# Relational graph layer: two edge chunks per PSUM bank and per ring addition, with waits carried by neighbouring instructions

## Chip, cores and metric

The kernel runs on one core of a Trainium2 chip. The metric is the device time of the whole launch in microseconds. Three runs of the kernel before gave 2538.44, 2532.08 and 2529.57 us, a median of 2532.08 us.

## The reference

There are 12500 nodes with 256 features and 212500 edges, sorted by destination. Each edge has one of 8 relation types.

```python
h = relu(layernorm(x))
hx = einsum('ni,rio->rno', h, weight)              # 8 relations
agg = segment_sum(hx[edge_type, src], dst)          # over 212500 edges
out = x + agg * 0.5**0.5 + h_bias + (h @ loop_weight) * 0.5**0.5
```

The sum over the edges and the product with the weight commute. The kernel first sums the rows of h per destination node and relation, and multiplies the sums with the 8 weight matrices afterwards.

## The kernel before

**First stage.** The nodes are normalised in 13 groups, and h, scaled and split into a high and a low fp16 half, is written to a table in HBM (one row of 1 KB per node). Edge preparation runs beside it: for each edge its place, `type * W + (node - first node of its chunk)`, is put in `slot`.

**Main stage.** The edges are cut into 1661 chunks of 128, and the chunks into 98 steps of K = 17 (the last has 12). A step stands for one tile of 128 nodes. In each chunk the destinations may lie at most W = 16 nodes apart, and with 8 relations that makes 128 columns. Per chunk:

- GpSimd (POOL in the profile) issues an indirect DMA (line 379) that gathers the 128 source rows into one of NB = 20 buffers. Before every fourth gather it waits on `summed` until the buffers of the next four are read. The last chunk of each of the first 96 steps is "raw": its rows of x were gathered in advance (line 368) and are normalised in fp32 on chip.
- TensorE (PE) multiplies the gathered rows (the weights operand) with a one-hot matrix (the moving operand, 128 columns): four fp16 matmuls, two halves of the features by high and low part (line 866), or fp32 matmuls for a raw chunk (line 862). The result, 128 features by 2 x 128 columns, goes into one of NSUM = 6 PSUM banks. The last matmul increments `summed`. Before its first matmul a chunk waits for its one-hot, its rows (`landed`) and its bank (`added`, line 859); the last of these is a wait that stands by itself in the queue.
- VectorE (DVE) waits on `summed` (line 717) and on its own last addition (line 719), adds the bank of 256 columns into a ring in SBUF (line 721), at an offset read into a register (line 707, one load for four chunks), and then makes the one-hot of the chunk one step further on (line 657; for a raw chunk line 654). The ring holds the sums of four tiles, plus W columns of spill that are merged every fourth step (line 676).

**The tile product.** When all chunks up to the end of step t+1 are added, ScalarE (ACT) copies tile t out of the ring into `stage` (line 472) and clears its place (line 474). In step t+2 TensorE turns the tile's own rows (line 796, after the fourth chunk, k = 3) and works the 18 fp32 products of 256 columns in between the chunks from k = 5 on (lines 827 and 832): two behind each of the chunks 5 to 10, one behind each of 11 to 16. A product appears in the profile as two matmuls. In step t+3 VectorE scales the product and adds x and the bias (lines 683 and 686), and SyncE stores it.

Engines only meet at semaphores, and every queue is worked in the order written in the code: `tensor_step` for TensorE, `vector_step` for VectorE, `gather` for GpSimd, `stage_tile` for ScalarE. After the last step come 32 products for the last two tiles (line 820). If an edge list doesn't fit the windows, another branch (`general_*`) is taken; it isn't taken here.

## Time and profile before

| | |
|---|---|
| median of three runs | 2532.08 us |
| profiled execution, its own time | 2533.4 us |
| its span, first to last instruction | 2531.7 us |
| mean granted clock of TensorE | 0.813 |
| PE busy | 1652.0 us (65%) |
| POOL busy | 1574.8 us (62%) |
| DVE busy | 1200.2 us (47%) |
| ACT busy | 527.3 us (21%) |

The span is the time from the first to the last instruction on the engines. A share of busy time alone doesn't say what bounds the kernel: no engine is busy for more than two thirds of the span. The first 199 us are the first stage; the rest is the main stage, in which a step takes about 23.4 us. The granted clock is the share of 2.4 GHz at which TensorE was let run; 0.50 is 1.2 GHz.

### The profile page before, as it was taken

To read this page: it belongs to the slowest core of one execution; us is meant where nothing else is said; L and a number is where in the kernel's file an instruction comes from. 1 tells how busy PE (TensorE), PEld (TensorE's weight loads), DVE (VectorE), ACT (ScalarE), POOL (GpSimd) and SP (SyncE) were. 2 spreads that over 40 slices of the span, in tenths; PEclk is the share of its full clock that TensorE was granted. 3 is DMA by queue.
4 is the path that set the end of the run, shared out by engine and by line. 5 is a ranking of instruction groups with operands and counts; after the bars stand their busy time and mean duration, and the time that the engine had idled before them with its cause. 6 is when DMAs were issued, how large, how long until landed. Compare 5 with 4: busy or idle time off the path is not lost. (4 is left out here: it accounts for less than half of the span.)

```text
span 2531.7 us, 33850 instructions
## 1 busy us (share of the span) xinstructions
PE 1652.0 (65%) x10566; PEld 1277.3 (50%) x10566; DVE 1200.2 (47%) x4138; ACT 527.3 (21%) x525; POOL 1574.8 (62%) x1669
## 2 busy tenths in 40 slices
PE   0002676777777777767677677777766766776777
PEld 0001555555555555555555555555555555555556
DVE  4273454454444444454454454544544544444443
ACT  3161121121111111121121121121221221211111
POOL 7705666666666666666666666666666666666662
PEclk9999777887887787787778778778878877877878
DMA  7554333333333333333333333333333333333332
GB/s 280 171 195 137 99 109 110 101 110 107 106 107 107 110 102 109 110 101 109 110 100 111 107 107 107 108 109 102 109 111 100 111 109 102 109 107 108 106 107 59
DMA packets 129118, 289.93 MB, mean 115 GB/s; under 512 B 31934, under 2 KB 71866, under 8 KB 125870
## 3 DMA queue, kind: packets, MB, share of 16 engines
q0 software_dynamic: 79728, 217.82, 29.0%
q1 hardware_dynamic: 47378, 57.13, 7.0%
q10 hardware_dynamic: 1836, 12.80, 1.2%
q8 instruction: 91, 1.49, 0.2%
q14 instruction: 85, 0.70, 0.1%
HBM read 262.02 MB, written 25.60 MB: 114 GB/s over the span
## 5 line engine op out<-in xcount | busy, mean ns | idle before, releaser
L379 POOL DMA_INDIRECT rows<-h_table,src_i x1565 | 1481.2, 946 | 887.2 <-issue 489.0
L721 DVE TENSOR_TENSOR room<-room,psum 128x256 f32 x1661 | 699.0, 421 | 1201.1 <-PE psum L866 719.2
L827 PE MATMUL psum<-w_sb,room 128*128 128x256 f32 x3072 | 1081.8, 471 | 172.1 <-ACT room L472 80.6
L866 PE MATMUL psum<-onehot,rows 128*128 128x128 f16 x6260 | 718.9, 247 | 511.1 <-issue 259.3
L866 PEld LDWEIGHTS psum<-onehot,rows 128*128 128x128 f16 x6260 | 533.7, 111 | 776.6 <-issue 625.1
L827 PEld LDWEIGHTS psum<-w_sb,room 128*128 128x128 f32 x3072 | 626.0, 232 | 271.5 <-issue 114.0
L472 ACT COPY room<-room 128x2048 f32<-128x2048 f32 x96 | 182.2, 1898 | 1703.5 <-DVE room L721 1703.5
L657 DVE TENSOR_SCALAR onehot<-lane,base_i 128x128 f16<-128x128 f16 x1565 | 397.7, 255 | 1.8 <-issue 1.8
L474 ACT COPY room<-zeros 128x2048 f32<-128x2048 f32 x96 | 182.3, 1899 | 3.1
L910 PE MATMUL psum<-unfit_p,ones 128*1 128x4 f32 x2 | 0.2, 166 | 188.1 <-DVE room L584 188.1
L832 PE MATMUL psum<-w_sb,own_hT 128*128 128x256 f32 x384 | 119.7, 394 | 0.0
L368 POOL DMA_INDIRECT raw<-x,src_i x96 | 92.6, 965 | 31.2 <-issue 28.9
L910 PEld LDWEIGHTS psum<-unfit_p,ones 128*1 128x1 f32 x2 | 0.1, 80 | 188.1 <-issue 188.1
L862 PEld LDWEIGHTS psum<-raw_onehot,raw 128*128 128x128 f32 x384 | 57.7, 194 | 12.3 <-issue 7.8
L862 PE MATMUL psum<-raw_onehot,raw 128*128 128x128 f32 x384 | 60.2, 280 | 4.8 <-DVE room L721 4.6
L796 PE MATMUL psum<-ident,own 128*128 128x128 f16 x392 | 60.2, 306 | 0.0
L832 PEld LDWEIGHTS psum<-w_sb,own_hT 128*128 128x128 f32 x384 | 58.2, 191 | 0.1
L445 ACT ACTIVATE psum<-room,shift,rstd 128x256 f32<-128x256 f32 (+1 forms) x98 | 49.1, 552 | 35.3 <-remote 25.7
L462 ACT ACTIVATE raw<-raw,shift,rstd 128x256 f32<-128x256 f32 x96 | 48.5, 587 | 15.2 <-DVE shift L577 14.0
L425 ACT ACTIVATE std<-mv,eps 128x8 f32<-128x8 f32 (+1 forms) x25 | 7.5, 301 | 193.0 <-DVE mv L549 140.1
L683 DVE SCALAR_TENSOR_TENSOR result<-psum,own_x 128x256 f32<-128x256 f32 x98 | 40.9, 417 | 14.3 <-PE psum L820 13.8
L796 PEld LDWEIGHTS psum<-ident,own 128*128 128x128 f16 x392 | 44.3, 145 | 0.1
(49 smaller groups left out, 340.4 us busy)
## 6 DMA issues: line engine op xcount, KB each, us to landing
rows<-h_table,src_i POOLq DMA_INDIRECT x1565
own<-h_table SPq DMA_DIRECT2D x97, 128.0 KB
own_x<-x SPq DMA_DIRECT2D x97, 128.0 KB
out<-result SPq DMA_DIRECT2D x97, 128.0 KB
room<-x SPq DMA_DIRECT2D x12, 1024.0 KB
h_table<-room ACTq DMA_DIRECT2D x12, 1024.0 KB
w_sb<-weight SPq DMA_DIRECT2D x2, 1024.0 KB
raw<-x,src_i POOLq DMA_INDIRECT x96
```

The costliest lines, as they stand in the source:

```text
L368: nc.gpsimd.indirect_dma_start(out=raw[:, r, :], out_offset=None, in_=x[:, :], in_offset=bass.IndirectOffsetOnAxis(ap=src_i[:, c:c + 1], a ...
L379: nc.gpsimd.indirect_dma_start(out=rows[:, q % NB, :], out_offset=None, in_=table[:, :], in_offset=bass.IndirectOffsetOnAxis(ap=src_i[:, c ...
L445: last = nc.scalar.activation(hp[0:n, b, j, :], xg[0:n, i % XB, j, :], ACT.Relu, bias=shift[0:n, b, j:j + 1], scale=rstd[0:n, b, j:j + 1])
L472: nc.scalar.copy(stage[:, :, :], ring[:, :, ring_slot(t):ring_slot(t) + P]).then_inc(staged, 1)
L474: nc.scalar.copy(ring[:, :, ring_slot(t):ring_slot(t) + P], zeros[:, :].unsqueeze(1).broadcast_to([P, HR, P])).then_inc(cleared, 1)
L657: nc.vector.tensor_scalar(onehot[:, c % K, :], lane[:, :], slot[:, c:c + 1], None, ALU.is_equal).then_inc(onehot_ready, 1)
L721: nc.vector.tensor_tensor(window, window, sum_of(c).rearrange("p (a w) -> p a w", w=W), ALU.add).then_inc(added, 1)
L796: last = nc.tensor.matmul(ps_hT[:, h * P:(h + 1) * P], own[:, b, part * D + h * P:part * D + (h + 1) * P], ident[:, :], start=(part == 0), ...
L827: nc.tensor.matmul(ps_out[:, 0:D], stage[:, m, :], w_sb[:, h, r, :], start=(m == 0), stop=False)
L832: last = nc.tensor.matmul(ps_out[:, 0:D], own_hT[:, h, :], w_sb[:, h, R, :], start=False, stop=(h == H - 1))
L862: last = nc.tensor.matmul(sum_of(c)[:, h * P:(h + 1) * P], raw[:, s, h * P:(h + 1) * P], raw_onehot[:, :], start=True, stop=True)
L866: last = nc.tensor.matmul(sum_of(c)[:, h * P:(h + 1) * P], rows[:, q % NB, part * D + h * P:part * D + (h + 1) * P], onehot[:, k, :], star ...
```

## The change

- W goes from 16 to 24, so a one-hot has RW = 192 columns and is written for 16 chunks ahead (OH) where it was 17.
- Two neighbouring chunks (a pair) are measured from the first node of the pair and summed into one PSUM bank, 384 columns wide. There are 831 pairs. `summed` and `added` count pairs.
- VectorE adds a pair into the ring at once. Its offsets are loaded once per 17 pairs.
- The waits on `added`, `onehot_ready` and `hT_copied` in TensorE's queue are moved from the front of a chunk to the second, third and fourth matmul of the pair's last chunk. The bank that they wait for is that of the next pair. On VectorE, the waits on `x_landed`, `stored` and its own `added` are placed ahead of the addition's neighbours, the two one-hots.
- The statistics of raw rows are made two rows at a time in four pairs.

```diff
-    W = P // R
+    W = 24
+    RW = R * W
+    PAIRS = -(-E_CHUNKS // 2)
+    OH = 16
-        onehot = sb("onehot", [P, K, P], fp16)
+        onehot = sb("onehot", [P, OH, RW], fp16)
...
-                    pool.wait_ge(summed, gathered[q - NB + NB_STEP - 1] + 1)
+                    pool.wait_ge(summed, gathered[q - NB + NB_STEP - 1] // 2 + 1)
...
-                    dve.wait_ge(summed, c + 1)
-                    if c > 0:
-                        dve.wait_ge(added, c)
-                    window = ring[:, :, bass.ds(offs[k % 4], W)]
-                    nc.vector.tensor_tensor(window, window, sum_of(c).rearrange("p (a w) -> p a w", w=W),
+                    dve.wait_ge(summed, u + 1)
+                    window = ring[:, :, bass.ds(ring_offsets[u % K], W)]
+                    nc.vector.tensor_tensor(window, window, sum_of(u).rearrange("p (a w) -> p a w", w=W),
                                             ALU.add).then_inc(added, 1)
-                    if c + K < E_CHUNKS:
-                        make_onehot(c + K)
-                    if k == 1 and s > 2:
-                        finish_tile(s - 3)
+                    if k == 0 and t >= 0:
+                        dve.wait_ge(x_landed[t % 2], 16 * (t // 2 + 1))
+                    if k == 1 and t >= 2:
+                        dve.wait_ge(stored[t % 2], 16 * (t // 2))
+                    if 2 * u + OH < E_CHUNKS:
+                        make_onehot(2 * u + OH)
+                    dve.wait_ge(added, u + 1)
+                    if 2 * u + 1 + OH < E_CHUNKS:
+                        make_onehot(2 * u + 1 + OH)
+                    if k == 1 and t >= 0:
+                        scale_product(t, P, t % 2, ps_out)
...
+            def gathered_chunk(u, c, turned):
+                q, first, final = gather_of[c], c == 2 * u, c == chunks_of(u)[-1]
+                pe.wait_ge(landed[q % NB], 16 * (q // NB + 1))
+                for i in range(2 * H):
+                    h, part = i // 2, i % 2
+                    if final and i == 1 and u % 2 == 1 and u + 1 < PAIRS:
+                        pe.wait_ge(onehot_ready, gathers_before(min(2 * u + 6, E_CHUNKS)))
+                    if final and i == 2 and turned > 0:
+                        pe.wait_ge(hT_copied, turned)
+                    if final and i == 3 and NSUM <= u + 1 < PAIRS:
+                        pe.wait_ge(added, u + 2 - NSUM)
+                    last = nc.tensor.matmul(sum_of(u)[:, h * RW:(h + 1) * RW],
+                                            rows[:, q % NB, part * D + h * P:part * D + (h + 1) * P],
+                                            onehot[:, c % OH, :], start=first and i == 0, stop=final and i == 2 * H - 1)
+                return last
...
-                    for a, b in ONEHOT_GROUPS:
-                        if k == a:
-                            pe.wait_ge(onehot_ready, gathers_before(min(K * s + b, E_CHUNKS)))
-                    if is_raw(c):
-                        pe.wait_ge(s_norm, LN_GROUPS + 2 + s // G)
-                        pe.wait_ge(raw_onehot_ready, s + 1)
-                    else:
-                        q = gather_of[c]
-                        pe.wait_ge(landed[q % NB], 16 * (q // NB + 1))
-                    if c >= NSUM:
-                        pe.wait_ge(added, c - NSUM + 1)
+                    last = (raw_chunk if is_raw(c) else gathered_chunk)(u, c, turned)
+                    if c == chunks_of(u)[-1]:
+                        last.then_inc(summed, 1)
```

## Rows read from the trace of the kernel before

**Rows 1.** Span and mean granted clock of the core.
```profile
core 0: 2531.7 us, clock 0.813
```

**Rows 2.** Instruction groups by form: line, engine, shapes, count; busy us, mean ns; idle before.
```profile
L379 POOL DMA_INDIRECT rows<-h_table,src_i x1565 | 1481.2, 946 | 887.2 <-issue 489.0 <-PE psum L866 209.5 <-remote 188.7
L721 DVE TENSOR_TENSOR room<-room,psum 128x256 f32 x1661 | 699.0, 421 | 1201.1 <-PE psum L866 719.2 <-remote 279.9 <-PE psum L862 124.6
L657 DVE TENSOR_SCALAR onehot<-lane,base_i 128x128 f16<-128x128 f16 x1565 | 397.7, 255 | 1.8 <-issue 1.8
L584 DVE TENSOR_TENSOR room<-psum,room 128x2048 f16<-128x2048 f32 x12 | 27.4, 2285 | 2.9 <-ACT room L451 2.8
L472 ACT COPY room<-room 128x2048 f32<-128x2048 f32 x96 | 182.2, 1898 | 1703.5 <-DVE room L721 1703.5
```

**Rows 3.** Waits of the whole span: waiter, released by: us in total, times, longest.
```profile
DVE room L721 <- PE psum L866: 719.2, 336, 8.1
DVE room L721 <- remote: 279.9, 131, 5.1
PE psum L866 <- DVE room L721: 229.4, 136, 5.3
POOL rows L379 <- PE psum L866: 209.5, 102, 2.2
POOL rows L379 <- remote: 188.7, 100, 4.3
```

**Rows 4.** Timeline of one step: start, length, engine, line, count, idle before it.
```profile
1201.40 0.61 PE L862 MATMUL psum<-raw_onehot,raw 128*128 128x128 f32 x4
...
1207.23 0.42 DVE L721 TENSOR_TENSOR room<-room,psum 128x256 f32 x1 [2.25 <-remote]
...
1208.47 0.42 DVE L721 TENSOR_TENSOR room<-room,psum 128x256 f32 x1
...
1208.61 1.06 PE L866 MATMUL psum<-onehot,rows 128*128 128x128 f16 x8
1208.81 0.28 DVE L654 TENSOR_SCALAR raw_onehot<-lane,base_i 128x128 f32<-128x128 f16 x1
...
1210.88 2.08 PE L827 MATMUL psum<-w_sb,room 128*128 128x256 f32 x4 [1.22 <-ACT room L472]
...
1214.65 0.39 PE L866 MATMUL psum<-onehot,rows 128*128 128x128 f16 x4
...
1215.79 0.39 PE L866 MATMUL psum<-onehot,rows 128*128 128x128 f16 x4
...
1221.46 0.39 PE L866 MATMUL psum<-onehot,rows 128*128 128x128 f16 x4
...
1222.17 0.39 PE L866 MATMUL psum<-onehot,rows 128*128 128x128 f16 x4
```

**Rows 5.** Windows: length; busy (count) of PE, PEld, DVE, ACT, POOL; clock; DMA.
```profile
1207.46:1214.28 6.82, 5.26 (x27) 4.26 (x28) 5.16 (x18) 4.07 (x3) 5.30 (x6) 0.50 0.45 130
1227.95:1238.10 10.15, 6.14 (x32) 4.81 (x33) 5.94 (x20) 4.07 (x3) 6.54 (x7) 0.50 0.38 120
1201.00:1224.40 23.40, 16.80 (x113) 13.13 (x112) 10.67 (x36) 4.07 (x3) 15.06 (x17) 0.85 0.36 107
```

**Rows 6.** Timeline of GpSimd: the first gather, three early waits, the last gather.
```profile
199.09 0.94 POOL L379 DMA_INDIRECT rows<-h_table,src_i  x1 [73.57 <-issue]
...
233.03 0.94 POOL L379 DMA_INDIRECT rows<-h_table,src_i  x1 [4.27 <-remote]
...
250.45 0.94 POOL L379 DMA_INDIRECT rows<-h_table,src_i  x1 [2.75 <-remote]
...
267.71 0.94 POOL L379 DMA_INDIRECT rows<-h_table,src_i  x1 [2.56 <-remote]
...
2492.97 0.95 POOL L379 DMA_INDIRECT rows<-h_table,src_i  x1 [0.30 <-issue]
```

**Rows 7.** Timeline of the end: TensorE's last four chunk matmuls.
```profile
2511.31 0.39 PE L866 MATMUL psum<-onehot,rows 128*128 128x128 f16 x4
```

More of the change, by code:

```diff
@@ L142, in relational_graph_layer, with sum_of @@
         hp = psum[:, :, :].rearrange("p (b g) (j d) -> p b (g j) d", b=2, j=2)
-        last_out = [sums[(E_CHUNKS + i) % NSUM] for i in range(2)]
-        def sum_of(c):
-            return sums[c % NSUM][:, 0:HR * W]
+        last_out = [sums[(PAIRS + i) % NSUM] for i in range(2)]
+        def sum_of(u):
+            return sums[u % NSUM][:, 0:HR * W]
         s_x = [sem(f"x_loaded{i}") for i in range(XB)]
@@ L466, in stage_tile @@
             def stage_tile(t):
-                act.wait_ge(added, chunks_before(t + 2))
+                act.wait_ge(added, pairs_before(t + 2))
                 if t % RING == 0:
@@ L760, in _ @@
                 dve.wait_ge(s_const, 3)
-                for c in range(K):
+                for c in range(OH):
                     make_onehot(c)
@@ L815, in last_products @@
                 t = TILES - 2 + i
-                pe.wait_ge(added, E_CHUNKS)
+                pe.wait_ge(added, PAIRS)
                 if t % RING == 0:
@@ new lines, in raw_chunk @@
+            def raw_chunk(u, c, turned):
+                r, first, final = c // K, c == 2 * u, c == chunks_of(u)[-1]
+                if r % G == 0:
+                    pe.wait_ge(s_norm, LN_GROUPS + 2 + r // G)
+                pe.wait_ge(raw_onehot_ready, r + 1)
+                for h in range(H):
+                    if final and h == 0 and u % 2 == 1:
+                        pe.wait_ge(onehot_ready, gathers_before(min(2 * u + 6, E_CHUNKS)))
+                    if final and h == 1 and turned > 0:
+                        pe.wait_ge(hT_copied, turned)
+                    if final and h == 1 and u + 1 >= NSUM:
+                        pe.wait_ge(added, u + 2 - NSUM)
+                    last = nc.tensor.matmul(sum_of(u)[:, h * RW:(h + 1) * RW], raw[:, r, h * P:(h + 1) * P],
+                                            raw_onehot[:, :], start=first and h == 0, stop=final and h == H - 1)
+                return last
@@ L844, in tensor_step @@
             def tensor_step(s):
-                count = chunks_before(s + 1) - K * s
+                chunks = [c for u in range(pairs_before(s), pairs_before(s + 1)) for c in chunks_of(u)]
                 todo = HR + H if s >= 2 else 0
-                for k in range(count):
-                    c = K * s + k
-                    for a, b in ONEHOT_GROUPS:
-                        if k == a:
-                            pe.wait_ge(onehot_ready, gathers_before(min(K * s + b, E_CHUNKS)))
-                    if is_raw(c):
-                        pe.wait_ge(s_norm, LN_GROUPS + 2 + s // G)
-                        pe.wait_ge(raw_onehot_ready, s + 1)
-                    else:
-                        q = gather_of[c]
-                        pe.wait_ge(landed[q % NB], 16 * (q // NB + 1))
-                    if c >= NSUM:
-                        pe.wait_ge(added, c - NSUM + 1)
-                    for h in range(H):
-                        if is_raw(c):
-                            last = nc.tensor.matmul(sum_of(c)[:, h * P:(h + 1) * P], raw[:, s, h * P:(h + 1) * P],
-                                                    raw_onehot[:, :], start=True, stop=True)
-                        else:
-                            for part in range(2):
-                                last = nc.tensor.matmul(sum_of(c)[:, h * P:(h + 1) * P],
-                                                        rows[:, q % NB, part * D + h * P:part * D + (h + 1) * P],
-                                                        onehot[:, k, :], start=(part == 0), stop=(part == 1))
-                    last.then_inc(summed, 1)
@@ L870, in tensor_step @@
+                for k, c in enumerate(chunks):
+                    u = c // 2
+                    turned = s - 2 if k == 3 else 0
+                    if s == STEPS - 1 and k in (7, 9):
+                        turned = TILES - 2 + (k - 7) // 2
+                    last = (raw_chunk if is_raw(c) else gathered_chunk)(u, c, turned)
+                    if c == chunks_of(u)[-1]:
+                        last.then_inc(summed, 1)
                     if k == 3 and s >= 2:
                         own_rows(s - 2)
-                    if s == STEPS - 1 and k in (6, 8):
-                        own_rows(TILES - 2 + (k - 6) // 2)
+                    if s == STEPS - 1 and k in (7, 9):
+                        own_rows(TILES - 2 + (k - 7) // 2)
@@ L874, in tensor_step @@
                     if k >= FIRST_PRODUCT:
-                        now = -(-todo // (count - k))
+                        now = -(-todo // (len(chunks) - k))
                         for m in range(HR + H - todo, HR + H - todo + now):
```

72 lines of the change are left out of this document (39 added, 33 removed).

## The prediction

> **What bounds the kernel now.** I read the span and clock first [rows 1], then the instruction groups [rows 2], the waits [rows 3], a timeline of one step [rows 4], windows over it [rows 5], and both ends of GpSimd's queue [rows 6]. The reader should see a queue that could run alone, and two engines that hold each other up.
>
> The queue is GpSimd's. A gather takes 0.95 us and the next starts 0.30 us behind it. Its waits on TensorE sum to 209.5 + 188.7 = 398.2 us in 202 places [rows 3]; 0.30 us of each would pass anyway, so 337.6 us is stall. From the first gather's start to the last's are 2492.97 - 199.09 = 2293.88 us [rows 6]; less 337.6 and over 1564 gathers, one costs 1.251 us. A step of 16 gathers can't take less than 20.0 us. It takes 23.4: two stalls of about 1.7 us per step. So TensorE frees buffers too late, and GpSimd is a floor close below.
>
> The two engines are TensorE and VectorE. In a step VectorE is busy 10.67 us of 23.40 and TensorE 16.80 [rows 5]. VectorE's idle time ahead of line 721 is 1201.1 us [rows 2], nearly all laid to TensorE or "remote" [rows 3]. Yet the data were there: the raw chunk's matmuls start at 1201.40, and the addition of that chunk, the one right ahead of the raw one-hot at 1208.81, starts at 1208.47, and had been held back by an earlier one that waited 2.25 us [rows 4]. The sum reaches VectorE several microseconds after the matmul's record ends. While that lasts, TensorE fills its six banks and stops too: 229.4 us in 136 waits [rows 3]. What delays the increment no row names. I take it as a delay that falls on exchanges between the engines, about five of 2.25 us per step ((719.2 + 279.9)/98 is 10.2 us), mostly not on columns.
>
> **The change part by part.** All sums are per step of 17 chunks (8.5 pairs), against the profiled execution (2533.4 us, span 2531.7, so 1.7 us outside it; 1.3 us over the median of the runs).
>
> *VectorE.* 17 additions of 0.421 us become 8.5 of 384 elements. The same kind with 2048 elements takes 2.285 us, so (2.285 - 0.421)/1792 = 1.04 ns per element, and 384 take 0.554 us [rows 2]. 7.16 us become 4.71: 2.4 us less. The 17 one-hots grow by 64 elements: between nothing (a fixed cost fills the 0.255 us) and 64 x 1.04 = 67 ns, so 0 to 1.1 us; I take 0.04 us each, 0.7 us, since fp16 without a PSUM operand shouldn't cost what the sum with one does. Net -1.7 us of 10.67, on an engine idle for 12.7. Fewer register loads and own waits: 0, no row charges VectorE for them. The merge and clear of the spill grow by the same slope, 0.13 us each every fourth step: nothing. The paired raw statistics are the same instructions in fewer places: nothing. Moving x_landed and stored ahead of one-hots puts those one-hots and TensorE's later chunks behind two DMAs, but these were issued about a step before; 0, and if late, up to one such DMA in each step.
>
> *TensorE.* 64 chunk matmuls get 64 more columns. Four take 0.39 us at full clock with the last one's tail; eight at half clock 1.06 [rows 4]. By the columns, 64 more are 27 ns at 2.4 GHz and 53 ns at 1.2 GHz: 1.7 to 3.4 us, and 0.2 for the raw chunk; 2.0 at full clock. Work now, from starts of line 866: a chunk with two products 1215.79 - 1214.65 = 1.14 us, with one 1222.17 - 1221.46 = 0.71 [rows 4], so six at 1.14, five at 0.71, the raw one about 0.9, and the first five with the own rows about 1.3 together: 12.6 us at full clock. After: 14.6. The standing waits on `added` leave the queue: bounds are nothing and the idle they end, 229.4/98 = 2.3 us; I take nothing for their form alone. The wait on the next pair's bank now stands on the fourth matmul of this pair's last chunk. Behind it queue that pair's own increment, so VectorE's next addition and GpSimd's next four gathers, and the products. So only four other pairs, 8 chunks, can be complete and unadded where it was 5 chunks. That is the gain: a delay of several us is covered by 8 chunks at GpSimd's 1.25 us, 10 us, where it had 5. It also halves the exchanges. The `hT_copied` wait asks for a copy made a step ago: nothing.
>
> *GpSimd.* Its wait may ask for one chunk more than before (the pair), 1.25 us of its 16 chunks of lead: nothing while TensorE keeps up. *The start* keeps its waits: 4.27, 2.75 and 2.56 us less 0.30 each, 8.7 us [rows 6]; the wider pair could lift one or two, so 0 to 9 us; I keep all. The extra load of 98 rows of the destination list and a different view in the placing of edges are hidden under the 199 us of normalisation. Narrower margins could send the edges to the general branch, were any pair to span over 24 nodes; 256 sorted edges span some 15, and the old limit allowed 16 for 128.
>
> If halved exchanges and deeper cover take away only 2.3 + 2.0 of the 6.6 us for which TensorE idles in a step (23.40 - 16.80), the step is down to GpSimd's floor. What is late next is GpSimd itself.
>
> **Sum.** Last gather's end 2493.92, less the stalls but the early ones, 337.6 - 8.7 = 328.9: 2165.0. From TensorE's last chunk matmuls to the end were 2531.7 - 2511.7 = 20.0 us [rows 7], which stay (the last 32 products). Between the last gather and those matmuls were 17.8 us, as TensorE ran 16 chunks behind; now it runs close behind the landing. Bounds 1.5 and 17.8; I take 5. Outside the span 1.7. That gives 2192, and 8 us for the few steps in which raw statistics make VectorE late: **2200 us**.
>
> **A rule against it.** Row first: gathers take 0.94 to 0.95 us in the timelines [rows 6] and 946 ns in the mean [rows 2], with VectorE busy 10.67 of 23.40 us beside them [rows 5]; nothing shows them stretched. The Trainium skill, SBUF — State Buffer, § Who interferes with whom, says that VectorE in a two-port mode, which tensor_scalar can enter, locks GpSimd out of the ports that it writes descriptors with. By that rule each longer one-hot could hold a gather back for its added time. As a mechanism of this kernel: 17 x 67 ns = 1.1 us per step on the floor, 2200 + 110 = 2310. The steady 946 ns speaks against it.
>
> **Rivals.** (A) TensorE becomes the bound. Half-clock stretches of 6.82 and 10.15 us alternate with full ones, and each costs half its length [rows 5]. With 14.6 us of work, 3.4 to 5.1 lost to the clock, and 1.2 to 2.3 us of waiting for the staged tile (1.22 in [rows 4]; the copy itself takes 1.90 [rows 2]), a step is 19.2 to 22.0 us; above 20.0 it wins. At 22.0: 23.4 - 22.0 = 1.4, times 98 = 137, so 2395; the middle, 21.2, is 2320. For it: the matmuls grow by a sixth. Against: the clock fell after idle patches at the banks, and those go. (B) VectorE's waits keep their length in spite of the pairs: 12.7 idle and 10.67 - 1.7 = 9.0 busy make 21.7; 1.7 x 98 = 167, so 2365. For it: the delay's cause is unknown. Against: halved exchanges. (C) Slower. The delay belongs to TensorE, whatever a bank holds; its idle 6.6 us stays, because the bank's wait has moved ahead of the pair's own increment, and the wider matmuls are paid in full. Price 2.0 us at full clock, 3.6 at half, about 2.2 at the mix: +216, so 2750. It decides once less than 2.2 of the 6.6 us goes. For it: no row proves the cover argument. (D) Nothing moves: the idle that goes equals the added columns, or the depth does nothing: 2532. (E) The port rule above, 2310.
>
> **How the numbers follow.** Forecast 0.50, its own range 2175 to 2240; A 0.25; B 0.08; C 0.12; D 0.03; E 0.02. Anything within 0.3%, 7.6 us, is what a measurement of this kernel can't tell from no change. Faster: 0.50 + 0.25 + 0.08 + 0.02 = 0.85; same 0.03; slower 0.12. The lowest that the floor allows is 199.1 + 1565 x 1.251 + 1.5 + 20.0 + 1.7 = 2180, less a few us of tail: low end 2172. The high end takes in A and B to 2400, and leaves out C and D.
>
> **What would show it.** Right: gathers 1.25 us apart with stalls under 20 us in total after the start; VectorE's addition near 0.55 us; the matmuls of 192 columns half again as long; steps of 20 us. A shows as stalls of GpSimd on line 866's successor with TensorE busy over 85% and the clock at or under 0.8; B as VectorE idle over 12 us a step; C as steps over 25 us. The prediction is wrong if GpSimd still waits for more than 100 us in all, or a gather takes other than 0.95 us.

## The result and the profile after

The changed kernel takes 2552.99 us (median of 10 runs, 2548.28 to 2557.35), the kernel before on the same chip 2537.19 (10 runs, 2529.57 to 2538.62). The ratio is 1.007, with an interval of 1.0058 to 1.0083: a little slower, where 2200 us was forecast. Nothing that was meant to shorten the step did so, and the large losses that were feared did not come either.

The page of the changed kernel, its busy times and four of its slices:

```profile
PE 1674.9 (66%) x10566; PEld 1358.4 (53%) x10566; DVE 1001.0 (39%) x3308; ACT 532.3 (21%) x525; POOL 1585.8 (62%) x1669
...
PE   0003677677676687677677677677667776777768
...
DVE  4273343343343343343334343343433433434333
...
POOL 7706666666666666666666666666666666666662
PEclk9997788888888888888888888788888788788889
```

Its instruction groups by form, with the columns of [rows 2]:

```profile
L386 POOL DMA_INDIRECT rows<-h_table,src_i x1565 | 1492.2, 953 | 901.7 <-issue 486.7 <-PE psum L870 247.3 <-remote 167.7
L842 PE MATMUL psum<-w_sb,room 128*128 128x256 f32 x3072 | 1025.9, 453 | 562.3 <-DVE result L695 418.7 <-issue 132.7 <-ACT room L479 10.8
L870 PE MATMUL psum<-onehot,rows 128*128 128x192 f16 x6260 | 794.2, 260 | 107.2 <-issue 83.7 <-DMA rows<-h_table,src_i 21.3 <-DVE room L731 0.9
L731 DVE TENSOR_TENSOR room<-room,psum 128x384 f32 x831 | 458.7, 552 | 1421.5 <-PE psum L870 706.2 <-remote 583.4 <-issue 90.7
L669 DVE TENSOR_SCALAR onehot<-lane,base_i 128x192 f16<-128x192 f16 x1565 | 397.8, 300 | 1.8 <-issue 1.8
```

Its waits, with the columns of [rows 3]:

```profile
DVE room L731 <- PE psum L870: 706.2, 297, 9.5
DVE room L731 <- remote: 583.4, 150, 11.8
...
PE psum L842 <- DVE result L695: 418.7, 66, 11.2
POOL rows L386 <- PE psum L870: 247.3, 139, 3.4
...
POOL rows L386 <- remote: 167.7, 82, 4.3
```

The reader should see three things. VectorE does less work: 458.7 us of additions where [rows 2] had 699.0. It waits more for it: 1421.5 us ahead of the addition, where it was 1201.1. And GpSimd waits for 247.3 + 167.7 = 415.0 us where it was 398.2 [rows 3]. TensorE's waits for a bank (229.4 us) are down to 0.9, but its products now wait for 418.7 us on VectorE's `scaled`: a wait that the prediction had not seen.

The 23.6 us by which the span grew can be found (of one profiled execution each; the medians are 15.8 us apart). The gathers are 7 ns longer each (953 for 946): 1565 x 0.007 = 11 us. GpSimd's stalls, 0.30 us of each wait taken off, are 415.0 - 221 x 0.30 = 348.7 where they were 337.6: 11 us. The rest is small: the first gather starts 1.0 us later (200.06), 2.5 us lie between the gathers beyond these two, and the end behind the last gather is 1.9 us shorter.

The step, a timeline of the changed kernel (start, length, engine, line, count, idle before it):

```profile
1202.22 1.68 PE L842 MATMUL psum<-w_sb,room 128*128 128x256 f32 x4 [3.83 <-DVE result L695]
...
1206.16 0.95 POOL L386 DMA_INDIRECT rows<-h_table,src_i  x1 [0.30 <-issue]
...
1208.77 0.56 DVE L731 TENSOR_TENSOR room<-room,psum 128x384 f32 x1 [4.81 <-remote]
...
1208.91 0.94 POOL L386 DMA_INDIRECT rows<-h_table,src_i  x1 [1.81 <-remote]
...
1217.70 0.95 POOL L386 DMA_INDIRECT rows<-h_table,src_i  x1 [0.30 <-issue]
...
1220.44 0.55 DVE L731 TENSOR_TENSOR room<-room,psum 128x384 f32 x1 [3.38 <-remote]
1220.58 0.94 POOL L386 DMA_INDIRECT rows<-h_table,src_i  x1 [1.93 <-remote]
```

And the same place of the kernel before, GpSimd and VectorE (the addition at 1207.23 between the first two is in [rows 4]):

```profile
1204.52 0.94 POOL L379 DMA_INDIRECT rows<-h_table,src_i  x1 [0.30 <-issue]
...
1207.44 0.94 POOL L379 DMA_INDIRECT rows<-h_table,src_i  x1 [1.98 <-remote]
...
1207.85 0.42 DVE L721 TENSOR_TENSOR room<-room,psum 128x256 f32 x1
...
1216.21 0.95 POOL L379 DMA_INDIRECT rows<-h_table,src_i  x1 [0.30 <-issue]
...
1219.03 0.42 DVE L721 TENSOR_TENSOR room<-room,psum 128x256 f32 x1 [1.61 <-PE psum L866]
...
1219.26 0.94 POOL L379 DMA_INDIRECT rows<-h_table,src_i  x1 [2.10 <-remote]
```

Read both in the same way. Where GpSimd stops, VectorE's long wait ends 2.6 to 2.8 us after the start of its last gather (1204.52 to 1207.23, 1216.21 to 1219.03; changed: 1206.16 to 1208.77, 1217.70 to 1220.44), and GpSimd's next gather follows 0.14 to 0.23 us later. The prediction read this as "TensorE frees buffers too late, so GpSimd stops". The rows allow the other order too: GpSimd stops, and *then* TensorE's finished sums become visible. The trace's semaphore events show that the long stalls go this way. From 700 to 1700 us of the kernel before there are 85 stalls, of 1.74 us in the mean beyond the usual 0.30 and each eight gathers after the last; in these 1000 us there are 82 bursts of three to six of TensorE's increments less than 0.2 us apart, and all 82 lie inside those stalls, 78 of them 2.6 to 2.7 us after the start of the last gather. Not every increment waits for a stall, though: of the 719 recorded in this stretch 389 fall into the stalls, and the other 330 come while GpSimd gathers, mostly one at a time. The changed kernel has 79 stalls of 1.89 us, four, eight or twelve gathers apart (17, 35 and 26 times); there 157 of 338 increments fall into them, with 20 bursts of three. For the kernel before 8 x 1.251 + 1.74 = 11.75 us, and twice that, 23.5 us, is the step.

How late the sums are, as the time from the recorded end of a chunk's (a pair's) last matmul (which the profile models) to the start of VectorE's addition, in the mean over the same stretch: 4.88 us in the kernel before, 3.48 in the changed one. The experiments start there.

### The profile page after: what moved, and what is told of

Its sections match the earlier page's. It is cut to its first block, busy times and chain, and to the rows that moved or that the text cites. A ratio compares the mean times of both kernels' runs of the same rounds, so it can differ in the third digit from the quotient of the medians.

```text
span 2555.3 us, 28385 instructions
## 1 busy us (share of the span) xinstructions
PE 1674.9 (66%) x10566; PEld 1358.4 (53%) x10566; DVE 1001.0 (39%) x3308; ACT 532.3 (21%) x525; POOL 1585.8 (62%) x1669
## 4 chain that ended last, share of the span: by engine, by line
PE 57%; another core or an unknown queue 16%; DVE 11%; issue 8%; ACT 4%; DMA 2%; DVEq 1%; POOL 0%; POOLq 0%; SPq 0%; ACTq 0%
PE psum L842 32%; PE psum L870 20%; DVE room L731 5%; DVE onehot L669 3%; PE psum L847 3%; PE psum L887 2%; ACT room L479 2%; DMA room<-x 1%; DVE stats L549 1%; ACT psum L452 1%; DVE result L695 1%; PE psum L835 1%; DMA h_table<-room 0%; DVEq L718 0%
## 5 line engine op out<-in xcount | busy, mean ns | idle before, releaser
L842 PE MATMUL psum<-w_sb,room 128*128 128x256 f32 x3072 | 1025.9, 453 | 562.3 <-DVE result L695 418.7
L731 DVE TENSOR_TENSOR room<-room,psum 128x384 f32 x831 | 458.7, 552 | 1421.5 <-PE psum L870 706.2
L842 PEld LDWEIGHTS psum<-w_sb,room 128*128 128x128 f32 x3072 | 615.0, 228 | 649.1 <-issue 570.1
L870 PE MATMUL psum<-onehot,rows 128*128 128x192 f16 x6260 | 794.2, 260 | 107.2 <-issue 83.7
L870 PEld LDWEIGHTS psum<-onehot,rows 128*128 128x128 f16 x6260 | 590.1, 104 | 329.0 <-issue 175.9
L669 DVE TENSOR_SCALAR onehot<-lane,base_i 128x192 f16<-128x192 f16 x1565 | 397.8, 300 | 1.8 <-issue 1.8
L887 PE MATMUL psum<-raw_onehot,raw 128*128 128x192 f32 x384 | 79.8, 330 | 15.3 <-ACT raw L469 14.1
L486 ACT COPY own_hT<-psum 128x256 f32<-128x256 f32 x96 | 35.4, 369 | 160.8 <-remote 142.4
L698 DVE TENSOR_TENSOR result<-result,bias_b 128x256 f32<-128x256 f32 x98 | 41.6, 425 | 3.3
```

The lines of the kernel that those rows point to most:

```text
L669: nc.vector.tensor_scalar(onehot[:, c % OH, :], lane[:, :], slot[:, c:c + 1], None, ALU.is_equal).then_inc(onehot_ready, 1)
L731: nc.vector.tensor_tensor(window, window, sum_of(u).rearrange("p (a w) -> p a w", w=W), ALU.add).then_inc(added, 1)
L842: nc.tensor.matmul(ps_out[:, 0:D], stage[:, m, :], w_sb[:, h, r, :], start=(m == 0), stop=False)
L870: last = nc.tensor.matmul(sum_of(u)[:, h * RW:(h + 1) * RW], rows[:, q % NB, part * D + h * P:part * D + (h + 1) * P], onehot[:, c % OH, : ...
L887: last = nc.tensor.matmul(sum_of(u)[:, h * RW:(h + 1) * RW], raw[:, r, h * P:(h + 1) * P], raw_onehot[:, :], start=first and h == 0, stop= ...
```

## The experiments

Ratios are to the kernel before on the same chip. Theory G below is the one that grew out of the first runs: while GpSimd issues indirect gathers, TensorE's progress is held up, whatever a sum holds.

**Without gathers.** Kernels `e3` (before) and `e2` (changed): the loop gathers nothing after the first 20 and sums the same 20 buffers over and over.

```
-                for q in range(len(gathered)):
+                for q in range(NB):
...
-                        pe.wait_ge(landed[q % NB], 16 * (q // NB + 1))
+                        pe.wait_ge(landed[q % NB], 16)
```

> The same on the kernel before: only 20 gathers, the work of the other engines unchanged, the sums of the wrong rows. Theory 1: the idle times of 2.26 us ahead of VectorE's additions vanish, steps of 14 to 16 us, 1650 to 1800 us. Theory 2: they stay at 2.26 us, 2450 us or more.

> The changed kernel with GpSimd issuing only the first 20 gathers; TensorE multiplies the same 20 buffers again and again, so the sums are of the wrong rows. Theory 1 (TensorE's increments of the finished sums reach VectorE late for a reason tied to the gathers' traffic): additions follow their matmuls within 0.4 us all along, steps of 15 to 17 us, about 1750 to 1900 us. Theory 2 (the lateness is TensorE's own, from its queue of matmuls and waits): lags of 2 to 8 us and idle patches of VectorE remain, and with GpSimd gone the time falls by less than 5%, over 2430 us.

Measured: 1625.33 us, ratio 0.6332 [0.6315, 0.635], and 1875.36, ratio 0.7306 [0.7283, 0.7329]. A sum now reaches VectorE 1.07 us after its matmul in the mean (it was 4.88), and 0.59 us in the changed kernel (3.48). `e3` is a little below even the range that was expected, 1650 to 1800. The groups of the kernel without gathers, changed version:

```profile
L842 PE MATMUL psum<-w_sb,room 128*128 128x256 f32 x3072 | 890.3, 404 | 166.1 <-DVE result L695 163.9 <-ACT room L479 2.3
L870 PE MATMUL psum<-onehot,rows 128*128 128x192 f16 x6260 | 725.8, 250 | 22.9 <-DMA rows<-h_table,src_i 22.4 <-issue 0.4
```

Two results. The delay comes with the gathers. And without them the changed kernel is 15% slower than the kernel before (1875 to 1625): TensorE works nearly all the time, waits 163.9 us for `scaled`, and has the 64 added columns to do; how the 250 us divide between the two was not measured. With the gathers both hide.

**Which part of a gather.** Kernel `e7`: the same bytes into the same buffers with the same waits, but as plain transfers of 128 rows in a row from SyncE's queue; the tiles' transfers moved to GpSimd's. `e6`: 64 bytes per row and not 1 KB. `e11`: 64 rows and not 128. All three compute other sums.

```
+ (e7)                    sp.dma_start(rows[:, q % NB, :], table[first:first + P, :]).then_inc(landed[q % NB], 16)
...
+ (e6)                out=rows[:, q % NB, 0:n], out_offset=None, in_=table if q < NB else table.rearrange("n (a b) -> (n a) b", b=n),
...
+ (e11)                n = P if q < NB else P // 2
```

> The kernel before with each gather replaced by a plain DMA of 128 neighbouring table rows of 1 KB from SyncE's queue (wrong rows, the same bytes per buffer and the same waits), the tiles' own loads and stores going to GpSimd's queue. If the row traffic as such delays the increments: 2450 us or more. If it is the indirect gathers of GpSimd: the loop without them sets the time, 1620 to 1850 us.

> The kernel before with gathers of 64 bytes per row instead of 1 KB from the 21st on (wrong values; the waits and the count of gathers and descriptors are unchanged). If the bytes moved delay TensorE's increments: the stalls go and GpSimd's floor sets the time, 2180 to 2230 us, or less if a gather gets cheaper. If the descriptors or the instruction do: 2500 us or more.

> The kernel before, but from the 21st gather on each gather fetches 64 rows and not 128 (the other half of the buffer keeps old rows, so that half of the sums is left out). Theory G1 (the delay goes with the number of row descriptors that GpSimd writes and the DMA rings take): a gather costs GpSimd clearly less than 0.95 us, the lags of TensorE's increments shrink with it, and the time falls below 2200 us. Theory G2 (the delay goes with the gather as an instruction): GpSimd's 0.95 us and the step's 23 us stay, 2480 to 2560 us.

Measured: `e7` 1621.12 us, ratio 0.632 [0.6307, 0.6332]; `e6` 2565.85, 1.0001 [0.9989, 1.0013]; `e11` 2534.86, 1.0009 [0.9995, 1.0023]. The traffic is not it, the bytes are not it, the number of rows is not it (a gather of 64 rows takes 904 ns, and the stalls grow by as much as it saves). What is left is the indirect gather as GpSimd issues it. `e7` changed three things at once, the engine that issues, the kind of transfer and the order of the rows, and no run takes them apart: none has GpSimd issue plain transfers at this pace. The addition's group in `e7`, where [rows 2] has 1201.1 us of idle:

```profile
L724 DVE TENSOR_TENSOR room<-room,psum 128x256 f32 x1661 | 698.0, 420 | 284.8 <-PE psum L869 174.7 <-PE psum L865 28.9 <-DVE room L681 6.9
```

The Trainium skill, DMA: Bandwidth & Descriptors, § SWDGE vs HWDGE vs iDMA, says that GpSimd writes the descriptors of its transfers into rings by software while the queues of SyncE and ScalarE use hardware. `e7` and the kernel before issue the rows' transfers in these two ways, and their times are 1621 and 2565 us; since `e7` changed more than the way, no run here shows that it is the reason. The Trainium skill, SBUF — State Buffer, § Who interferes with whom, gives TensorE ports of its own and says that a transfer never contends with a compute engine. A reader would conclude from it that gathers can't hold TensorE up; `e3` and `e7` against the kernel before (1625 and 1621 us against 2567 and 2565) show that they do. No run shows which resource is shared, so whether it is at SBUF's ports, of which the page speaks, is open.

**The parts of the change.** `e4` is the kernel before with one-hots and matmuls of 192 columns, the sums still by chunks. `e8` is the changed kernel with TensorE's waits back at the front. `e1` is the changed kernel with the finish of a tile at the top of VectorE's step:

```
             def vector_step(s):
                 t = s - 3
+                if t >= 0:
+                    finish_tile(t)
...
-                    if k == 1 and t >= 0:
-                        scale_product(t, P, t % 2, ps_out)
```

> The kernel before with one-hots and matmuls of 192 columns instead of 128 (the added columns are zero and are not added into the ring); everything else as before, one chunk per bank. The price of the columns alone. Theory 1 (late increments set the step, columns are mostly covered): +0 to 1.5%, 2530 to 2575 us. Theory 2 (TensorE bound, columns paid in full, 2.0 to 3.6 us of 23.4 per step): +8 to 14%, 2740 to 2880 us.

> The changed kernel with TensorE's waits put back to the front: on added (for this pair's own bank, so all 6 banks count) and onehot_ready ahead of a pair's first matmul, hT_copied ahead of the own rows. Theory 1 (late increments; the place of the wait matters little): within 1% of the changed kernel. Theory 2 (the wait for the next pair's bank ahead of this pair's own increment is what eats the gain): 3% or more faster than the changed kernel, under 2500 us.

> The changed kernel with one edit: VectorE scales and finishes tile s-3 at the top of step s, ahead of the step's first addition, instead of behind the addition of its second pair. Theory 1 (in the changed kernel the next tile's product waits for this scaling, 418.7 us in 66 waits, because the scaling queues behind two additions whose sums arrive late): the waits of line 842 on line 695 go, and up to 4.3 us per step with them; 2250 to 2400 us. Theory 2 (TensorE is short of time for its wider matmuls and a half clock, and the wait only shows it): the idle time moves to other waits, within 1% of the changed kernel, 2530 to 2575.

Measured: `e4` 1.0005 [0.9994, 1.0016], `e8` 1.0018 [1.0005, 1.0032], `e1` 2548.07 us, 0.9923 [0.9901, 0.9945]. The columns are free here. The kernel before takes 2537 us on the chip of the changed kernel and 2567 and 2565 us on those of `e1` and `e8`, so a comparison of their ratios with 1.007 goes over two chips and is rough. With its waits at the front the changed kernel stands at 1.0018 for 1.007; half a per cent between two chips shows no effect of the waits' place. The finish is worth more: `e1` is 0.8% under the kernel before on its own chip, which is shown, and about 1.5% under the changed one. Its time is in the range of its second theory (2530 to 2575 us), not of the first, which had it at 2250 to 2400. Its waits, GpSimd's and VectorE's:

```profile
DVE room L733 <- remote: 712.7, 192, 15.3
DVE room L733 <- PE psum L866: 521.5, 224, 5.1
...
POOL rows L386 <- remote: 244.5, 109, 4.5
```

The 418.7 us of waits for `scaled` are gone (4.2 are left), but only some 37 us came of it (0.0147 of 2537): the mean time from the matmul to the addition is 4.5 us in `e1`, where the changed kernel has 3.48. TensorE's waiting turned into VectorE's.

**Gathers with no tie to the loop.** `e5`: from the 21st on the gathers go to two buffers aside, and GpSimd waits only for its own transfer of two gathers ago; the loop sums old rows.

```
+                    if n >= 2:
+                        pool.wait_ge(aside_landed[n % 2], 16 * (n // 2))
```

> The kernel before, its gathers from the 21st on going to two buffers aside that nobody reads, at GpSimd's own pace; TensorE multiplies the first 20 buffers again and again (wrong rows). All traffic of the gathers, none of their waits between engines. Theory 1a (the traffic or GpSimd's work itself delays TensorE's increments): VectorE's idle patches of 2.3 us stay, the tile loop takes over 20 us per step while gathers run. Theory 1b (the delay comes from the ring of waits between GpSimd and TensorE): the tile loop runs as without gathers, 14 to 15 us per step, and the span is that of GpSimd's queue, 2160 to 2250 us, with TensorE and VectorE done near 1620.

Measured: 2714.88 us, ratio 1.0584 [1.055, 1.0617], but the loop is done near 1750 us and the gathers run on alone. Windows of `e5`, with the columns of [rows 5], beside the gathers and after the loop:

```profile
300.00:1740.00 1440.00, 1272.94 (x10098) 1047.29 (x10097) 1069.53 (x3647) 430.12 (x380) 825.39 (x871) 0.95 0.37 106
1800.00:2600.00 800.00, 0.00 (x0) 0.00 (x0) 0.00 (x0) 0.00 (x0) 498.47 (x528) 0.50 0.30 86
```

This went against theory G as it then stood: 871 gathers in 1440 us (one per 1.65), and TensorE did 7.0 matmuls per us beside them. GpSimd paused here as well, at its own transfers (839.2 us in 1135 waits over the whole run). So four kernels took the ties apart. `e13` keeps only GpSimd's wait for TensorE, `e14` only TensorE's waits for landed gathers, `e15` neither, all with 20 small buffers aside (64 bytes per row, as `e6`), so that GpSimd is not slowed by its own transfers; `e16` keeps both ties with 40 such buffers.

```
+                    if n >= 20:
+                        pool.wait_ge(aside_landed[n % 20], 16 * (n // 20))
```

> The kernel before; from the 21st gather on each fetches 64 bytes per row into 20 small buffers aside, and TensorE sums rows that are already there (so the sums are other ones). GpSimd waits for TensorE as before, TensorE doesn't wait for these gathers. Theory L (TensorE's waits for landed gathers are a part of the delay): it goes, GpSimd's stalls go, 2200 us or less. Theory G (gathers at GpSimd's full rate delay the increments by themselves, and GpSimd's stalls let them through): 2480 to 2560 us with the 340 us of stall kept.

> As the run with GpSimd's wait alone, but the other way: TensorE waits for each of these gathers to land, GpSimd does not wait for TensorE (for its own transfer of 20 gathers ago alone), so it never has to stall. Gathers then end near 199 + 1565 x 1.25 = 2155 us. Theory L: TensorE's increments stay late and the loop takes 23 us per step while gathers run, then 15 us: at 2155 us it has done 83 of 98 steps, 15 are left, 2155 + 15 x 15 + 20 = 2400 us. Theory W (the delay needs GpSimd waiting on an engine): the loop follows the gathers, 2200 us. Theory G: as L, 2400 us.

> Neither wait: TensorE doesn't wait for these gathers, GpSimd not for TensorE. Gathers end near 2155 us and the program 10 to 45 us later whatever the loop does, so the step of the loop is what is read. Theory G: 20 to 23 us per step, VectorE's additions end with or after the gathers. Theories L and W: 15 to 17 us per step, the additions end near 1750 us, as they did with gathers at 1.5 us.

> Both waits, small buffers, but 40 of them: GpSimd may be 40 gathers ahead and not 20. If the time is a delay that depth covers (the prediction's assumption): GpSimd's stalls fall under 50 us, 2200 to 2250 us. Theory G or L (a rate: the increments are late as long as gathers run at full rate, whatever the depth): stalls of 300 to 360 us stay, 2500 to 2560 us.

Measured: `e13` 2546.14 us, 1.0031 [1.0019, 1.0043]; `e14` 3668.86, 1.4453 [1.4391, 1.4515]; `e15` 3675.63, 1.448 [1.4418, 1.4542]; `e16` 2555.33, 1.0066 [1.0043, 1.0089]. Nobody expected 3670 us. The slices of `e15`:

```profile
PE   0010011101101111110110111189999999999999
...
POOL 7257777777777777777777777600000000000000
```

Its windows, beside the gathers and behind them:

```profile
620.00:1500.00 880.00, 107.75 (x315) 52.94 (x314) 36.01 (x128) 16.84 (x18) 668.51 (x630) 0.63 0.07 7
2400.00:3600.00 1200.00, 1113.40 (x9210) 926.06 (x9209) 959.51 (x3332) 389.31 (x345) 0.00 (x0) 0.99 0.10 29
```

And its timeline:

```profile
606.61 0.94 POOL L383 DMA_INDIRECT aside<-h_table,src_i  x1 [0.30 <-issue]
607.22 0.10 PEld L875 LDWEIGHTS psum<-onehot,rows 128*128 128x128 f16 x1 [2.52 <-issue]
607.85 0.95 POOL L383 DMA_INDIRECT aside<-h_table,src_i  x1 [0.30 <-issue]
608.62 0.27 PE L875 MATMUL psum<-onehot,rows 128*128 128x128 f16 x1 [2.21 <-issue]
609.11 0.94 POOL L383 DMA_INDIRECT aside<-h_table,src_i  x1 [0.30 <-issue]
610.02 0.10 PEld L875 LDWEIGHTS psum<-onehot,rows 128*128 128x128 f16 x1 [2.69 <-issue]
```

This is the finding of the study. When GpSimd hardly ever stops, TensorE starts one instruction per gather: a weight load, a gather later its matmul (315 + 314 in 880 us, beside 630 gathers). Nothing it waits for is missing: 1213.1 of its 1235.8 us of idle ahead of these matmuls are "issue", its rows have been there for hundreds of microseconds, and in `e15` neither engine waits for the other. Behind the last gather it does 7.7 matmuls per us. `e13` and `e16` say the rest: TensorE's wait for the landed rows has no part in it, and twice the depth takes nothing off the stalls. Here what keeps the loop moving is that GpSimd runs out of buffers and has to stop.

It is the pause that counts, and not the pace of the gathers between two pauses: most gathers are 1.25 us apart in `e15` and in the kernel before alike. The first two windows of `e15`'s gathers, a later one, and the eight gathers between two pauses of the kernel before:

```profile
205.00:220.00 15.00, 5.51 (x40) 3.67 (x40) 4.17 (x14) 5.73 (x2) 11.34 (x12) 1.00 0.91 296
220.00:235.00 15.00, 2.39 (x16) 1.39 (x16) 2.76 (x9) 0.00 (x0) 11.35 (x12) 1.00 0.29 80
...
250.00:265.00 15.00, 1.19 (x4) 0.93 (x4) 0.59 (x2) 2.52 (x6) 11.33 (x12) 1.00 0.08 7
```

```profile
1207.44:1218.61 11.17, 8.84 (x49) 6.77 (x49) 5.77 (x20) 4.07 (x3) 7.58 (x8) 0.69 0.44 129
```

`e15` starts 40 matmuls in its first 15 us, 16 in the next 15 and 4 in the window shown last. The kernel before starts some 50 between two pauses, and then comes the pause. Why a pause lets TensorE go on for about that many matmuls, no run shows.

**Whom GpSimd waits for, and how often.** `e9` and `e10` let it wait for VectorE's addition instead of TensorE's sum, in the kernel before and in `e1`; `e12` lets it wait ahead of every gather.

```
-                    pool.wait_ge(summed, gathered[q - NB + NB_STEP - 1] + 1)
+                    pool.wait_ge(added, gathered[q - NB + NB_STEP - 1] + 1)
```

> The kernel before, with one wait exchanged: GpSimd's gathers wait for VectorE's addition of the chunk that last used the buffer, where they waited for TensorE's summation of it. The addition comes after the summation, so it is the later of the two. Theory P (TensorE's increments become visible late because GpSimd itself waits on that semaphore while it gathers): the lag of the increments goes, GpSimd's two stalls per step go, 110 steps at 20.0 us give about 2200 us, ratio about 0.87. Theory G (the gathers delay TensorE's increments whoever waits for them): VectorE's addition waits for the same late increment and comes 0.3 to 0.6 us after it, so each of the two stalls of a step is as long or 0.3 us longer: between 2540 and 2630 us, ratio 0.995 to 1.03.

> The changed kernel with the finish of a tile at the top of the step and GpSimd's gathers waiting for VectorE's addition of the pair. Theory P: as for the kernel before, about 2200 us (at most 2260, since the products then run at the clock that is left), ratio 0.87 to 0.89. Theory G: the version with the finish at the top gave 0.992 of the kernel before; a release by pairs comes as late as before or 0.6 us later at two places of a step, so 0.992 to 1.04 (2540 to 2660 us).

> The kernel before, with GpSimd's wait for a free buffer ahead of every gather instead of once for a batch of them. Theory G (gathers back to back keep TensorE's increments from becoming visible, and the stall is what lets them through): finer waits make the stalls shorter and more frequent, the sum of them stays, 2500 to 2600 us, ratio 0.99 to 1.02. If instead the batch wait itself costs (a batch released by its last chunk): a gain of up to one chunk's time, 1.25 us of each stall, 2 per step over 110 steps, 275 us: 2290 us, ratio 0.90.

Measured: `e9` 2710.71 us, 1.0689 [1.0656, 1.0721]; `e10` 2619.13, 1.0329 [1.0302, 1.0357]; `e12` 2537.6, 1.0011 [0.9995, 1.0028]. Theory P is out: another semaphore does not free TensorE. `e9` is above the range of theory G, which had priced only the 0.3 us of the addition. GpSimd's wait in `e9`, where the two of [rows 3] sum to 398.2:

```profile
POOL rows L379 <- DVE room L721: 568.4, 201, 6.2
```

`e12` has 127 stalls of 1.13 us from 700 to 1700 us in place of 85 of 1.74, and the same time: finer waits share out the same stall.

**Two ways to spend less stall.** `e18` is the kernel before with one matmul of 256 columns where two of 128 stood (the low halves of the rows are left out). `e17` is `e1` with short pauses:

```
+ (e17)                if q % 4 == 2 and q >= NB:
+ (e17)                    pool.wait_ge(landed[(q - 2) % NB], 16 * ((q - 2) // NB + 1))
...
+ (e18)                            last = nc.tensor.matmul(sum_of(c)[:, 2 * h * P:2 * (h + 1) * P],
+ (e18)                                                    rows[:, q % NB, h * P:(h + 1) * P],
+ (e18)                                                    onehot[:, min(k, K - 2):min(k, K - 2) + 2, :], start=True, stop=True)
```

> The changed kernel with the finish of a tile at the top of the step, and ahead of every fourth gather GpSimd waits for the landing of the gather two before it: a pause of 0.3 to 0.5 us beyond the usual 0.30, four times in a step of 16 gathers, beside the waits for TensorE that are there. Rate theory (TensorE needs 16 to 17 ns of GpSimd's stall per instruction, wherever it lies): the 1.2 to 2.0 us of pause take the place of as much of the two long stalls, and the time is that of the version without pauses, 0.992 of the kernel before, 0.985 to 1.00. Spread theory (short frequent pauses let the increments out early and the two long stalls go): 20.0 + 1.6 = 21.6 us per step where it was 23.4, 98 x 1.8 = 176 us less: 2370 us, ratio 0.93.

> The kernel before with half of the chunks' matmuls and weight loads, each matmul with 256 columns in place of 128 (the low half of each row is left out, and 128 of the columns are not used): 64 instructions of TensorE fewer of about 215 per step, the same columns, the same exchanges between the engines. Rate theory: 64 x 16.1 ns = 1.03 us less stall per step, 98 x 1.03 = 101 us: 2435 us, ratio 0.96 (0.95 to 0.97). Exchange theory (17 sums a step, each delayed whatever the number of matmuls): 2500 to 2560 us, ratio 0.99 to 1.01.

Measured: `e17` 2536.42 us, 1.001 [0.9993, 1.0026]: pauses make nothing better. (`e1` had 0.9923, on a chip where the kernel before takes 2567 us; whether the 0.9% between them is the pauses' cost or the chips' isn't shown.) `e18` 2521.42, 0.996 [0.9944, 0.9976]: 10 to 15 us where a price per instruction of TensorE would have given 101. The rate theory falls, at least with its 16 ns.

What all of them share is the mean pace of the gathers. Gathers from 700 to 1700 us, read from one window each (without a stall it would be 1000/1.251 = 799). `e1`, `e4`, `e6` and `e8` are from chips on which the kernel before takes 2565 to 2567 us and not 2532 to 2538, which alone makes 681 into about 672:

| kernel | gathers | kernel | gathers |
|---|---|---|---|
| before | 681 | e12, waits for each | 683 |
| changed | 675 | e13, TensorE free | 682 |
| e1, finish first | 678 | e16, ring of 40 | 682 |
| e4, 192 columns | 674 | e17, pauses | 683 |
| e8, waits in front | 671 | e18, half the matmuls | 687 |
| e11, half the rows | 681 | e6, 64 bytes per row | 672 |
| e10, e1 waiting for VectorE | 659 | e9, waits for VectorE | 630 |

The counts of the kernel before and of the changed one are read here:

```profile
700.00:1700.00 1000.00, 643.87 (x681) 0.79 0.36 107
```

```profile
700.00:1700.00 1000.00, 643.20 (x675) 0.84 0.36 106
```

A gather per 1.46 to 1.49 us, whatever else is altered, save in the two that release later. It can be read as an equilibrium of two engines: at 1.40 us per gather in the mean TensorE does 0.36 matmuls per us (`e15`), at 1.47 the 4.6 that the loop needs (4045 in the 880 us from 620 to 1500 of the kernel before), at 1.65 it does 7.0 (`e5`), near the 7.7 behind the gathers. If the curve is so steep, less work for TensorE or VectorE moves the point where they meet by almost nothing. That is argued, not shown: the three points are kernels whose pauses lie differently, and no run varied the pauses alone over this range.

## Why the prediction was wrong

**The step that failed** is the one under TensorE: "That is the gain: a delay of several us is covered by 8 chunks at GpSimd's 1.25 us, 10 us, where it had 5. It also halves the exchanges." The delay is no fixed latency. Much of it ends when GpSimd pauses (389 of 719 increments fall into the stalls), and a GpSimd with more buffers only pauses later: a ring of 40 gave 1.0066 with 85 stalls in 1000 us as before, and pairs gave 1.007. Of the 328.9 us to be taken off the last gather's end none came, and the last gather starts later, not earlier (2518.50 us, where [rows 6] has 2492.97). The prediction had named the delay, had said that no row names its cause, and had still put 0.50 + 0.25 + 0.08 on its going; it had laid the whole of it to the pair of engines that showed it, and taken the third as the victim.

**Two slips in the working.** "If halved exchanges and deeper cover take away only 2.3 + 2.0 of the 6.6 us [...] the step is down to GpSimd's floor" leaves out the added columns, which the prediction itself puts at 2.0 us. By its own terms TensorE then works 16.8 + 2.0 us and idles 2.3, a step of 21.1 us and not 20.0, 108 us more in all; for the floor 5.4 of the 6.6 us had to go. And the "5" beside "10 us" is a count of chunks: five chunks at 1.25 us cover 6.25 us, and the delay was 4.88 us in the mean.

**What bounds the kernel.** "TensorE frees buffers too late, and GpSimd is a floor close below" has the rows right and the arrow wrong, or half of it. The floor of 1.251 us per gather holds (most gathers of the changed kernel are 1.25 us apart), but no run reached it as a mean with TensorE keeping up: without pauses TensorE all but stands still (`e15`).

**Most sizes were right.** The addition of 384 elements was put at 0.554 us and takes 0.552. The one-hot of 192 columns was put at 0.295 and its record lasts 0.300; but the records overlap in the changed kernel, and all 1565 together keep VectorE busy for 397.8 us where [rows 2] has 397.7. Four matmuls of 192 columns took 0.49 us at full clock for 0.39, 25 ns each for 27. The columns are as forecast. VectorE saves (1200.2 - 1001.0)/98 = 2.0 us per step, a little more than the 1.7 that were put down. Neither counts: `e4` gives the columns 1.0005.

**A wait that was not seen.** The finish of a tile was costed by the two transfers that it waits for, at nothing. In the changed kernel TensorE's first product of the next tile waits for `scaled`, and VectorE comes to that only behind its second pair's addition, which is among the late ones: 418.7 us in 66 waits. The bank's waits of [rows 3] did go, as forecast (229.4 to 0.9), and this one took their place, later in the same queue. Put right, in `e1`, it gives back about 37 us (over two chips): the whole loss, and the small gain over the kernel before.

**The rivals.** A (TensorE the bound) needs it busy over 85%; it is at 66%. B (VectorE's waits keep their length) shows as over 12 us of idle a step; it is so, but the step didn't shrink by the 1.7 us saved. C had the direction and said that the delay stays "whatever a bank holds", which is so; it isn't TensorE's own, though (`e3`), and its price was wrong, since the columns aren't paid where TensorE waits anyway (`e4`). D, nothing moves, with 0.03, is nearest to what happened, by its second reason, "the depth does nothing"; the measured 15.8 us are still more than the 7.6 that it allows. E: the port rule would stretch the gathers with longer one-hots. `e4` has them, 272 ns for 255, and its gathers take 945 ns; the 953 of the changed kernel stay with the pairs (`e8` 955), and why is open.

**The signs that were set** did their work: "the prediction is wrong if GpSimd still waits for more than 100 us in all" (415.0).

**Open.** What holds TensorE back while GpSimd gathers is not settled: a path for increments and dispatch, or something that GpSimd's descriptors occupy. The burst comes 2.6 us after the last gather's start, and that gather's last packet ends 2.4 us after it, so the end of the transfer looks like the cause. It isn't: in `e16`, with 64 bytes per row, the last packet ends at 2.0 us and the burst still comes at 2.6. It comes at 2.8 to 2.9 us in `e11` and at 1.9 to 2.5 in `e12`, so it is no constant either. Why pauses help in `e5` and not in `e17` is not shown either; in `e5` the loop waited for no gather, and the pauses were more (871 gathers 1.65 us apart, where `e17` has one per 1.46).

## What to carry to other kernels

When two engines seem to wait for each other and the data were long there, look at what a third engine starts and stops at that moment, before pricing a deeper buffer: the cover argument needs a delay that ends by itself. A kernel that feeds TensorE with GpSimd's indirect gathers should be timed once with the gathers taken out and once with them untied; here that was 1625 and 3676 us around 2537 to 2567. Two such runs would have told that work saved on TensorE or VectorE pays next to nothing here (`e18`, with half of the chunks' matmuls, 0.4%). And an operation that is moved behind a later addition takes with it everything that waits for its semaphore: list these first.

## What the runs showed of the hardware

- Beside a long series of indirect gathers with hardly a pause (most 1.25 us apart, 1.40 in the mean), TensorE started one instruction (load or matmul) per gather: 629 in 880 us (`e15`). Where GpSimd paused after every eight gathers it started some 50 matmuls with their loads between two pauses (the kernel before). Without gathers 7.7 matmuls per us, each with its load.
- In the kernel before, from 700 to 1700 us, 389 of 719 recorded increments of TensorE fell into GpSimd's 85 pauses, most in bursts of three to six within 0.4 us. On average VectorE's addition started 4.88 us behind the matmul's end, and 1.07 us without gathers. Up to some 30 later matmuls with their loads had started by then. The Trainium skill, PSUM — Partial Sum Buffer, § Engine vs sequencer instructions, gives TensorE a queue 64 deep. Some 30 matmuls with their loads are about 60 instructions, which is of that size; no run shows that the queue is what limits them.
- A gather of 128 rows took GpSimd 946 ns and the next started 0.30 us behind it, with 1 KB or 64 bytes per row alike (`e6` 946); 64 rows took 904 ns.
- The same bytes by SyncE's queue in plain transfers of neighbouring rows held nothing up: 1621 us, where the kernel without gathers takes 1625.
